# Constants packed into wide arrays, weight folding after the decay stage, zero rows and expert weights issued with the head stage

## The edit

- The constants are laid side by side in a few wide arrays: `pack_a` for the decay stage, `pack_b` for the later stages, `pack_rows` and `pack_spots` for the token embedding. The two count rows, before broadcast from one row to 111 partitions by the transfer, now come written out for 128 partitions in one array. Sixteen transfers are left of the 47.
- The pixel tiles and the pads are loaded with 112 rows in place of 111.
- `rest_in` is split: the decay stage waits for `decay_in` (masks and `pack_a`), the end of the decay stage for `heads_in` (`pack_b` and pads).
- The folding of gains and shifts moves to the end of the decay stage: the matmuls stand ahead of the tail tile's on TensorE, in other PSUM banks, VectorE's additions behind the tail, and the scaling goes from GpSimd to ScalarE.
- The zero rows and the first layer's up weights are issued when the decay stage is done, ahead of the down weights; before, they followed the constants.

```diff
-        first_loads = [(count[:], a["c_count"].partition_broadcast(R)), (ident[:], a["c_ident"]),
-                       (rootcount[:], a["c_rootcount"].partition_broadcast(R))]
-        tok_loads = [(gsh[:], a["gsh"]), (bsh[:], a["bsh"])]
+        first_loads = [(ident[:], a["c_ident"]), (counts[:], a["c_counts"])]
+        tok_loads = [(pack_spots[:], a["pack_spots"])]
         tok_loads += [(wsh[:, s], a["wsh"][:, s]) for s in range(5)]
-        tok_loads += [(roles[:], a["c_roles"]), (clsrow[:], a["cls_tok"]), (tokbias[:], a["tok_bias"])]
-        rest_loads = [
-            (w_a[:], a["L0_attn_W_qkv"].rearrange("(c p) n -> p c n", p=KD)), (bqk_a[:], a["attn_bqk"]),
...
+        tok_loads += [(pack_rows[:], a["pack_rows"])]
+        decay_loads = [(masks[:], a["c_masks"]), (pack_a[:], a["pack_a"])]
+        heads_loads = [(pack_b[:], a["pack_b"])]
         for p in range(2):
...
+            heads_loads += [(qkpad[p][:], a["c_pads"]), (vone[p][:], a["c_vone"])]
...
-            for dst, src in rest_loads:
-                sp.dma_start(dst, src).then_inc(rest_in, 16)
-
-
-            sp.wait_ge(zero_set, 1)
-            for l in range(2):
-                sp.dma_start(xs[l].rearrange("(b p) d -> p b d", p=BLK),
-                             xb[:].unsqueeze(1).to_broadcast((BLK, BLOCKS[l], D))).then_inc(zero_filled, 16)
+            for dst, src in decay_loads:
+                sp.dma_start(dst, src).then_inc(decay_in, 16)
+            for dst, src in heads_loads:
+                sp.dma_start(dst, src).then_inc(heads_in, 16)
...
             sp.wait_ge(etok_done, TC)
             sp.wait_ge(tokrow_mm, 1)
-            load_w1(0)
             sp.wait_ge(A["h1_done"], TILES)
             for p in range(2):
                 sp.wait_ge(x_in[p], 16 * (PAIRS + 1))
+            sp.wait_ge(zero_set, 1)
+            for l in range(2):
+                sp.dma_start(xs[l].rearrange("(b p) d -> p b d", p=BLK),
+                             xb[:].unsqueeze(1).to_broadcast((BLK, BLOCKS[l], D))).then_inc(zero_filled, 16)
+            load_w1(0)
             load_w2(0)
...
             def load_pixels(p, t):
-                at = slice(t * R, (t + 1) * R) if isinstance(t, int) else bass.ds(t * R, R)
+                at = slice(t * RP, (t + 1) * RP) if isinstance(t, int) else bass.ds(t * RP, RP)
                 act.dma_start(xin[p][:], a["x"][at, :]).then_inc(x_in[p], 16)
...
+            def fold(l):
+                w = W[l]
+                act.wait_ge(shift_mm, l + 1)
+                for c in range(2):
+                    nc.scalar.activation(w["qkv"][0:KD, c], w["qkv"][0:KD, c], ACT.Copy, scale=w["gain"][:, c:c + 1]
+                                         ).then_inc(gain_folded, 1)
...
-            act.wait_ge(rest_in, REST_IN)
...
             decay_attention(tail())
+            act.wait_ge(heads_in, HEADS_IN)
+            fold(0)
+            fold(1)
...
-            dve.wait_ge(rest_in, REST_IN)
+            dve.wait_ge(decay_in, DECAY_IN)
...
             decay_attention(tail(), previous=pair(PAIRS - 1))
+            dve.wait_ge(heads_in, HEADS_IN)
+            sinks_scaled = st.did(V.tensor_scalar(sinks, sinks, HD ** 0.5, None, ALU.mult))
+            st.after(sinks_scaled)
...
+            for l in range(2):
+                dve.wait_ge(shift_mm, l + 1)
+                V.tensor_tensor(W[l]["qkv"][KD:KB, 0, 0:2 * D], ps[l][KD:KB, 0, 0:2 * D], W[l]["bqkv"][KD:KB, 0:2 * D],
+                                ALU.add).then_inc(bias_folded, 1)
...
-            pe.wait_ge(rest_in, REST_IN)
+            pe.wait_ge(decay_in, DECAY_IN)
             pe.wait_ge(masks_cast, 4)
-            fold(0)
-            fold(1)
-            pe.wait_ge(bias_folded, 4)
-            pe.wait_ge(gain_folded, 4)
             tokens(pair(0))
             with pe.Fori(0, PAIRS - 1) as i:
                 decay_attention(pair(i), pair_after(i))
             decay_attention(pair(PAIRS - 1), tail())
+            pe.wait_ge(heads_in, HEADS_IN)
+            pe.wait_ge(A["h0_done"], TILES)
+            fold(0)
+            fold(1)
             decay_attention(tail())
+            pe.wait_ge(bias_folded, 4)
+            pe.wait_ge(gain_folded, 4)
             heads(0)
...
-    tokens = np.pad(tokens, ((0, 2 * (PAIRS + 1) * R - T), (0, 0)))
+    tokens = np.pad(tokens, ((0, 2 * (PAIRS + 1) * R - T), (0, 0))).reshape(2 * (PAIRS + 1), R, KT)
+    tokens = np.pad(tokens, ((0, 0), (0, RP - R), (0, 0))).reshape(-1, KT)
```

More of the change, by code:

```diff
@@ L29 @@
 K1 = R + 1
+RP = R + 1
 KB = KD + 1
@@ L50 @@
 PER_PASS = (8,)
+PACK_A = 2 * 3 * D + 4 + D + R
+PACK_LAYER = 2 * 3 * D + 3 * D + 2 + 2 + 2 * D + 2 * EXPERTS + D
+PACK_B = 2 * HD + 2 * PACK_LAYER + 2 + 2 + HC + 1 + 2 * EXPERTS + EXPERTS * EXPERTS + TILES + FILLS + max(BLOCKS)
+PACK_ROWS = 2 * R + 2 * D
 def rows(t):
@@ L85, in build @@
         ident = sb("ident", [128, 128])
+        pack_a = sb("pack_a", [128, PACK_A])
+        pack_b = sb("pack_b", [128, PACK_B])
+        room_a, room_b = Room(pack_a[:]), Room(pack_b[:])
+        pack_rows = sb("pack_rows", [1, PACK_ROWS])
+        room_rows = Room(pack_rows[:])
+        pack_spots = sb("pack_spots", [TP, 2, 5, TC])
         identb = sb("identb", [K1, K1], BF16)
@@ L89, in build @@
         causal_k = sb("causal_k", [K1, HC, R], BF16)
-        decay = sb("decay", [R, R])
         w2 = sb("w2", [128, FB, EXPERTS, D])
         w2_room = Room(w2[:].rearrange("p b e n -> p (b e n)"))
-        count = w2_room.take([R, KT])
-        rootcount = w2_room.take([R, KT])
+        counts = w2_room.take([128, 2, KT])
+        count, rootcount = counts[0:R, 0], counts[0:R, 1]
         w1 = sb("w1", [128, 2, EXPERTS, FF])
         wsh = w1[0:TP].rearrange("p c e n -> p (c e n)")[:, 0:5 * TC * D].rearrange("p (s c d) -> p s c d", s=5, c=TC)
-        gsh = sb("gsh", [TP, 5, TC])
-        bsh = sb("bsh", [TP, 5, TC])
+        gsh, bsh = pack_spots[:, 0], pack_spots[:, 1]
         etok = w2_room.take([TP, TC, D])
-        clsrow = sb("clsrow", [1, D])
-        tokbias = sb("tokbias", [1, D])
+        roles = room_rows.take([1, 2, R])
+        clsrow = room_rows.take([1, D])
+        tokbias = room_rows.take([1, D])
         tokrow = sb("tokrow", [1, D])
-        roles = sb("roles", [1, 2, R])
         base = sb("base", [R, D])
[L109 to L113, removed]
+        w_a = room_a.take([KD, 2, 3 * D])
+        bqk_a = room_a.take([KD, 4])
+        bv_a = room_a.take([R, D])
+        decay = room_a.take([R, R])
+        ropecos = room_b.take([R, HD])
+        ropesin = room_b.take([R, HD])
         W = []
@@ L116, in build @@
             W.append(dict(
[L117 to L121, removed]
-            ))
[L123 to L127, removed]
+                qkv=room_b.take([KB, 2, 3 * D]), bqkv=room_b.take([KB, 3 * D]),
+                gain=room_b.take([KD, 2]), shift=room_b.take([KD, 2]),
+                proj=room_b.take([KB, 2, D]),
+                gate=room_b.take([KD, 2, EXPERTS]),
+                b2=room_b.take([EXPERTS, D]),
+            ))
+        gain2 = room_b.take([KD, 2])
+        shift2 = room_b.take([KD, 2])
+        sinks = room_b.take([128, HC])
+        rezero = room_b.take([R, 1])
+        bs = room_b.take([R, 2, EXPERTS])
+        earlier = room_b.take([R, EXPERTS, EXPERTS])
+        valid = room_b.take([R, TILES])
+        fills = room_b.take([R, FILLS])
+        blockno = room_b.take([1, max(BLOCKS)])
         h = sb("h", [R, TILES, D])
@@ L138, in build @@
         gates = sb("gates", [R, TILES, EXPERTS])
-        earlier = sb("earlier", [R, EXPERTS, EXPERTS])
         e_store = sb("e_store", [128, 2 * H * R])
@@ L151, in build @@
         gatesT = sb("gatesT", [EXPERTS, T])
-        valid = sb("valid", [R, TILES])
         below = sb("below", [R, R], BF16)
         ones = sb("ones", [R, R], BF16)
-        fills = sb("fills", [R, FILLS])
-        blockno = sb("blockno", [1, max(BLOCKS)])
         keep = sb("keep", [R, TILES, EXPERTS], BF16)
@@ L185, in slots @@
             return [sb(f"{name}_{p}", shape, dt) for p in range(2)]
-        xin = [w2_room.take([R, KT]) for _ in range(2)]
+        xin = [w2_room.take([RP, KT]) for _ in range(2)]
         zin = [w2_room.take([R, KT]) for _ in range(2)]
@@ L199, in build @@
         rot2 = [x.take([R, 2 * H, HD]) for x in rooms1]
-        qkpad = slots("qkpad", [R, 2, H, HP])
+        qkpad = slots("qkpad", [RP, 2, H, HP])
         vone = slots("vone", [K1, H, HP])
@@ L220, in build @@
         tok_in = sem("tok_in")
-        rest_in = sem("rest_in")
+        decay_in = sem("decay_in")
+        heads_in = sem("heads_in")
         etok_done = sem("etok_done")
@@ L334, in build @@
-        rest_loads = [
-            (w_a[:], a["L0_attn_W_qkv"].rearrange("(c p) n -> p c n", p=KD)), (bqk_a[:], a["attn_bqk"]),
-            (bv_a[:], a["attn_bv"].partition_broadcast(R)), (decay[:], a["c_decay"]), (masks[:], a["c_masks"])]
+        tok_loads += [(pack_rows[:], a["pack_rows"])]
```

(65 more changed lines are left out.)

## What the kernel has to compute

```python
h = tok(x, ln_weight, ln_bias, proj_weight, proj_bias)   # 16x16 patches of 5 shifted copies, layer norm, projection
h = concat([cls_tok, h])                                  # 32 x 37 x 192
n = layernorm(h); q, k, v = split(n @ W_qkv + b_qkv)
h = h + (q @ k.T / sqrt(192) * M) @ v                     # M[i, j] = 0.99 ** (i - j) for i >= j, else 0
n = layernorm(layernorm(h)) * ln1_g + ln1_b
q, k, v = heads(n @ qkv_w + qkv_b)                        # 12 heads of 16
x = n0 + softmax(q @ k.T / 4) @ v @ proj_w + proj_b       # n0 = layernorm(h); h = h + this block
y = sum over the top 2 of 8 experts of gate * (gelu(xn @ w1 + b1) @ w2 + b2)   # hidden 768
# second layer: rotary q and k, causal mask, a sink column in the softmax, then the top-1 expert of 8
```

## The kernel as it stood

| | |
|---|---|
| time, median of 3 | 877.99 us |
| profiled execution's own time | 882.5 us |
| span of the profile | 880.7 us |
| mean granted TensorE clock | 0.818 of full speed |
| TensorE matmul busy | 600.2 us (68%) |
| VectorE busy | 333.7 us (38%) |
| ScalarE busy | 209.1 us (24%) |
| GpSimd busy | 176.3 us (20%) |
| moved by DMA | 51.39 MB, mean 58 GB/s |

### One profiled run, no edit

One profiled execution on the slowest core, in us unless ns is written; L12 is line 12 of the kernel. 1 busy time (PEld: TensorE's weight loads), 2 busy tenths in 40 slices (PEclk: granted clock), 3 DMA queues, 4 the chain that ended last, 5 costly groups with the idle time before them and its releaser, 6 DMA issues.

```text
span 880.7 us, 12614 instructions
## 1 busy us (share of the span) xinstructions
PE 600.2 (68%) x4406; PEld 476.9 (54%) x4407; DVE 333.7 (38%) x888; ACT 209.1 (24%) x430; POOL 176.3 (20%) x168
## 2 busy tenths in 40 slices
PE   0170676878699986408999996009999763999920
PEld 0130366767477765306777775007787552777720
DVE  0260155664356544302333332334656441233310
ACT  0000021110044444003444441004343210444400
POOL 0100333332101110660000001851111014000051
PEclk9995698776599995558999999559999655999975
DMA  6532971010340000121111110249400001111111
GB/s 130 132 109 56 276 162 45 23 46 13 88 129 2 1 1 1 38 47 32 36 36 36 36 36 27 51 89 240 133 1 2 1 7 45 31 36 36 31 35 58
DMA packets 49744, 51.39 MB, mean 58 GB/s; under 512 B 11564, under 2 KB 42528, under 8 KB 49706
## 3 DMA queue, kind: packets, MB, share of 16 engines
q1 hardware_dynamic: 39892, 40.20, 17.4%
q0 software_dynamic: 8448, 5.59, 2.8%
q10 hardware_dynamic: 1368, 5.12, 1.6%
HBM read 38.67 MB, written 12.09 MB: 58 GB/s over the span
## 4 chain that ended last, share of the span: by engine, by line
PE 59%; POOL 11%; SPq 10%; DMA 6%; DVE 6%; issue 6%; ACT 1%; POOLq 0%; DVEq 0%; ACTq 0%
PE pm L1138 27%; PE ps L1138 22%; SPq L362 6%; PE pm L1141 5%; POOL xs L639 5%; POOL w L646 5%; PE ps L1141 5%; SPq L360 3%; DMA w<-in_x 3%; DMA xs<-xall,slot 1%; DMA w<-ys,slot 1%; POOL small L575 1%; ACT qT L428 0%; DMA xb<-xs 0%; ACT vone L428 0%
## 5 line engine op out<-in xcount | busy, mean ns | idle before, releaser
L1138 PE MATMUL ps<-w,xbT 97*128 (+1 forms) x344 | 123.1, 501 | 1.8 <-DVE xbT L1025 0.9
L646 POOL DMA_INDIRECT w<-ys,slot x33 | 46.1, 1396 | 269.4 <-DMA ys<-scratch 259.9
L536 ACT ACTIVATE e_store<-ps 128x384 f32<-128x384 f32 x86 | 42.2, 491 | 219.1 <-PE ps L1138 219.1
L1138 PE MATMUL pm<-w,scratch 128*128 x516 | 91.1, 326 | 2.3 <-DVE scratch L1030 2.3
L1138 PEld LDWEIGHTS ps<-w,xbT 97*128 97x128 f32 (+1 forms) x344 | 63.9, 196 | 39.7 <-issue 6.8
L1138 PEld LDWEIGHTS pm<-w,scratch 128*128 128x128 f32 x516 | 82.9, 190 | 3.3 <-issue 2.7
L1141 PE MATMUL pm<-ident,xn 111*96 111x111 f32 (+1 forms) x66 | 13.5, 291 | 68.7 <-DVE xn L788 50.7
L428 ACT ACTIVATE xnT<-pm 96x222 f32<-96x222 f32 (+1 forms) x33 | 11.3, 341 | 187.8 <-PE pm L1141 187.8
L639 POOL DMA_INDIRECT xs<-xall,slot x33 | 44.9, 1360 | 54.8 <-DVE slot L976 45.3
L536 ACT ACT_TABLE_LOAD x43 | 55.2, 1283 | 1.0 <-issue 0.2
L1138 PE MATMUL pm<-qkv,xnT 96*111 96x384 f32 (+7 forms) x176 | 50.7, 433 | 0.9 <-ACT xnT L428 0.9
(11 more groups left out here) (169 smaller groups left out, 1018.3 us busy)
## 6 DMA issues: line engine op xcount, KB each, us to landing
w<-in_w SPq DMA_DIRECT2D x4, 2304.0 KB
w<-in_w SPq DMA_DIRECT2D x12, 768.0 KB
w<-in_x ACTq DMA_DIRECT2D x12, 416.2 KB
xb<-xs SPq DMA_DIRECT2D x43, 96.0 KB, 1.9
ys<-scratch SPq DMA_DIRECT2D x43, 96.0 KB, 1.6
w<-in_wsh SPq DMA_DIRECT2D x5, 720.0 KB
xs<-xb SPq DMA_DIRECT2D x1, 2496.0 KB, 9.7
xs<-xb SPq DMA_DIRECT2D x1, 1632.0 KB, 15.1
```

Of the source, the lines that this page charges most:

```text
L536: nc.scalar.activation(hb[:, half * HALF:(half + 1) * HALF], ps[0][:, half, 0:HALF], ACT.Gelu).then_inc(m["gelu_done"], 1)
L646: nc.gpsimd.indirect_dma_start(out=back[0:rows(t), j, t, :], out_offset=None, in_=ys[l], in_offset=at).then_inc(back_in[t], 16)
L1138: return nc.tensor.matmul(dst, lhsT, rhs, start=first, stop=last, skip_group_check=True)
```

## Forecast, written ahead of the run

The prediction took the kernel before its first pass to be bound by loading constants, not arithmetic. Its sum was 878 - 50 (start) - 12 (decay passes) + 6 (given back) = 822 us, 8 times in 10 between 802 and 840.

## Measured

The kernel now needs 5.9% less time.

The changed kernel takes 822.95 us (median of 4 runs, 820.44 to 826.8) against 877.08 us for the kernel before, measured again beside it: ratio 0.9405, 95% interval 0.9327 to 0.9483, so faster by about 6%. The profiled execution took 826.8 us, the longest of the four; its span is 825.0 us at a mean granted clock of 0.824.

What follows compares the result with a forecast made beforehand.

Steps and rivals of the forecast that it cites:

- 50 us off for the start: Start, before the first pass over tiles: waits for constants, folds and first arrays shrink or go, about 50 us gained.
- The main mechanism: Start: the kernel is bound by the loading of constants, not by arithmetic, before its first pass over tiles.
- 25.6 for the wait for the last small constants: Start: VectorE's 25.6 us idle until the block numbers land goes, as the decay stage waits only for masks and one wide array.
- 11 for the folds: Start: two folds, 6.5 us of matmuls and 6.8 us of GpSimd scaling partly overlapped, leave it, worth about 11 us.
- 13 for the first arrays: Start: counts as full 128-partition rows, token weights still behind, gain 13 us of VectorE's 36.7 us first wait.
- the split of the wait: Start: the decay stage waits only for masks and one wide array, landing during the bias row, so 25.6 us go.
- The 28 GB/s: Decay passes: rate read from pixel waits of 14.98 and 12.64 us, 416 KB each.
- 12 us in the decay passes: Decay passes: 112 rows and moved traffic shorten two pixel waits; 12 of 27.6 us counted as gained.
- 6 us given back at the tail: Tail: shift matmuls ahead of the tail tile's and VectorE's bias-row additions before the last statistics cost 6 us.
- the 13 MB hide under the heads: Head stage: zero rows and both expert weights need 44 us at 307 GB/s and should hide under it.
- The rival, a late scatter at 887 us: Heads: the 13 MB run far slower, scatters wait some 65 us, time 887 us; chance of any slower result 0.02.

## Looking back

### Why the prediction came out right, and where its reasons did not hold

The forecast was 822 us and the kernel takes 822.95. The sum took 50 us off for the start and 12 for the decay passes, and gave 6 back at the tail. In the traces these became 54.0, 11.7 and 1.0 us, and 9.0 us were lost from the heads on, for which the sum had nothing. The main mechanism, constants that hold back the start, was right, and that is where the gain is. That the errors of 4, 5 and 9 us cancel to within 1 us is luck.

**The main cause is the start.** The first token products come at 47.77 us in place of 101.77, and these 54.0 us are about the whole net gain (822.95 against 877.08 us). The prediction had 50, as 25.6 for the wait for the last small constants, 11 for the folds and 13 for the first arrays. Splitting the wait and moving the folds, with all 47 transfers left as they were, brought 38.9 us of it (first token products at 62.86 us); the forecast for that part was 25.6 + 11 = 36.6. Moving the folds alone is worth 10.7 us there: put back ahead of the first pass in the changed kernel they moved the token products to 58.50 us.

**One part was credited to the wrong thing: the split of the wait.** The prediction said the 25.6 us go because the decay stage waits for less. With the constants packed in full rows everything has landed by then anyway: the changed kernel with the folds at the start, which waits for all constants there, begins the folds at 47.37 us with no wait for a transfer. Either the split or the packing in full rows removes this wait, and the change has both.

**The step that was mis-sized: 13 us for the first arrays; it is 15 to 17.5, and not the counts' alone.** The base row, made from the bias row, was copied at 63.4 us before and at 45.8 us after. The prediction gave this to the counts, now 128 rows of 128 partitions; VectorE's wait for them did fall by 26.4 us (36.7 to 10.3), but the bias row had to wait for `pack_rows`, issued behind the token weights, which landed at 29.44 us. The counts put back as two broadcasts to 111 partitions moved the token products to 64.46 us (837.84 us in all), but the pixel tiles put back to 111 rows did the same, 63.77 us (834.03 us in all), and with both at 111, in the kernel with only split wait and late folds, they came at 62.86 us. The two do not add: each of them alone holds the start back by 15 to 17 us, and only both together set it free. What ends last differs: with the counts back `pack_rows` landed only at 44.95 us; with the pixels back they landed at 41.10 us, and VectorE, which takes them first, began the token weights only at 48.15 us. No run has full rows with the 47 transfers, so that fewer transfers by themselves shorten the start is not shown; with one 111-row load left they did not.

**What a 111-row load does is seen where it runs nearly alone.** Before, two pixel loads in the window from 118 to 137 us (40 slices). Up to about 124 us other traffic fills the engines; behind it the pixels are nearly alone:

```profile
DMA  9999999999952111121111111211111211110000
GB/s 207 207 207 207 188 213 272 239 220 194 196 137 66 57 73 73 81 89 73 73 81 81 81 73 73 81 81 81 73 81 73 89 73 73 81 40 16 0 0 0
```

After, the same with 112 rows, in the window from 60 to 100 us:

```profile
DMA  0000000059930000000000000000005991000000
GB/s 0 0 0 0 0 0 0 0 119 380 288 89 0 0 0 0 0 0 0 0 0 0 0 0 0 0 0 0 0 0 123 369 311 58 0 0 0 0 0 0
```

The two 111-row loads move at 73 to 89 GB/s together, with one to two tenths of the 16 engines busy, 112 rows at up to 380 GB/s with over nine tenths busy. The 28 GB/s that the prediction read for one load is its 416 KB over the whole wait, though two loads were under way and other traffic filled the first microseconds. The Trainium skill, page "DMA: Bandwidth & Descriptors", section "Why a DMA increments its semaphore by 16 and not by 1", gives the rule: a transfer runs on the largest number of engines, 16 at most, that divides the outermost sizes of both its sides, which makes 3 engines for 111 rows and 16 for 112. The trace agrees: 3 of 16 is 0.19 of the engines, and the page's figure of about 27 GiB/s for an engine (section "Specifications") gives an estimate of 87 GB/s for three, where the trace shows 73 to 89.

At the start the constants on the other queue are loaded beside them. There the first pixels, which made a wait of about 13 us with little traffic in the decay stage (13.38 and 12.97 us), landed at 41.10 us when only they had 111 rows. That their few engines also carried a share of the constants would explain it; no trace shows the engines one by one. The same page, section "Issuing engines are not separate DMA queues", says that transfers of all issuing engines run on the same 16 and interleave. This case agrees: a 112-row load on ScalarE's queue landed after 11.4 us beside the zero rows and up weights on SyncE's queue, and after 4.1 us without them.

**Right in size, wrong in cause: 12 us in the decay passes.** They fell by 11.7 us (120.89 to 109.17). The prediction took the two waits for pixels in the chain, 14.98 and 12.64 us, and counted 12 of these 27.6 us as gained through 112 rows and the moved traffic. The step that failed is to price a wait by its length in the chain. The changed kernel with 111 pixel rows again shows waits of 13.38 and 12.97 us and its passes take 105.50 us; the changed kernel with only the folds at the start has 112 rows, no such wait and TensorE as long busy (86.37 against 85.92 us), and its passes take 105.25 us. So these 26 us of waits cost nothing. Nor does the traffic alone: with 112 rows, zero rows and up weights put back beside the passes leave them at 109.14 us. With only the wait split and the folds late, at 111 rows and with all 47 transfers, it does matter: 128.42 us with it and 113.65 us without, half of it TensorE's longer busy time (98.20 against 90.67 us). So slow pixels or neighbouring traffic alone lengthened nothing here, and both together did. The changed kernel with both put back was not run, so how much of the 11.7 us they make is open. Of these 4.4 us are TensorE's: it was busy 94.11 us in the passes before and 89.69 after with the same instructions, at a granted clock of 0.79 and 0.82.

**Too large: 6 us given back at the tail.** It is 1.0 us (14.06 to 15.08; with the folds at the start it is 14.06 again). The price itself is there: the shift matmuls stand in the chain with 4.04 us, where some 2 us of normalising stood before. But the tail's own matmuls right behind them ran at a granted clock of 1.00, where before they ran at 0.50, TensorE having been busy 0.77 of the 4.37 us ahead of them before and 4.60 of 6.31 us after. The same 20 took 2.25 in place of 4.14 us. Before, then after:

```profile
227.37 4.14 PE pm L1138 x20
158.91 4.04 PE ps L1136 x16
163.59 2.25 PE pm L1136 x20
```

With the counts alone put back the shift matmuls took 5.73 us and the tail 16.78 us, so the price lies between 1.0 and 2.7 us in these traces.

**Right: the 13 MB hide under the heads.** The rival, a late scatter at 887 us, did not come about. GpSimd's idle time before the scatters is 45.3 us in both traces, ended by VectorE's slots each time and by no transfer. With the folds at the start and the same moved traffic the part from the heads on took 644.09 us in the trace, against 643.98 before.

**Not foreseen: 9.0 us more from the heads to the end.** It is TensorE's clock in the profiled execution. TensorE is 9.95 us longer busy with the same work; over the first 26 us of the heads the granted clock is 0.65, against 0.89 before. It is no price of the late folds or the moved traffic: the changed kernel with 111 pixel rows, which has both, took 645.84 us for this part, before it was 643.98. Only the changed kernel and the one with the early traffic, which start at nearly the same time (47.77 and 46.50 us), have 652 to 653 us, and the clock of their first 26 us is 0.65 and 0.59, of all others 0.86 to 0.89. These are single executions: the other three of the changed kernel took 3.3 to 6.4 us less than the traced one, and their stretches are not known. What moves the clock there, and whether the change does it, is open.

### What to carry to other kernels

Look at the outermost size of every load before counting transfers: here 111 rows in place of 112 slowed a load four to five times and, at the start, what waited behind it, and one such load left, counts or pixels, was enough to lose the 15 to 17 us. Undo the parts of a change one by one before you believe their sum: here the split wait and the packing in full rows remove the same 25.6 us, and 112 rows and quiet queues seem to protect the same passes. A wait in the chain is a place to look and not a price: 26 us of waits for pixels stood in a stage of 105.50 us that took 105.25 us without them.

### What the runs showed of the hardware that was not expected

- One row of padding, 111 to 112, took the pixel loads from 73 to 89 GB/s (two together) to as much as 380 GB/s. That the same 111 rows hold the start back by 15 to 17 us was not foreseen.
- A 111-row load on ScalarE's queue, issued at 1.36 us, landed at 41.10 us behind the constants of SyncE's queue; with 112 rows VectorE's first wait took 10.3 us and ended with the counts.
- TensorE's granted clock moves between its two levels within a stage. A group of eight matmuls in the first heads took 2.14 us at a granted clock of 1.00, the upper level (2.4 GHz), in the changed kernel with 111 pixel rows and 4.11 us at 0.50, the lower (1.2 GHz), in the changed one:

```profile
193.01 2.14 PE pm L1136 x8
```

```profile
181.39 4.11 PE pm L1136 x8
```

Ahead of these, in the tail, TensorE was busy 7.86 us of about 15.1 in both kernels and had run at 0.89 and 0.93. That does not tell the two apart, so the profiled span carries some 5 to 9 us (an estimate from the 5.7 us by which the first heads grew and the 9.0 us of the whole part) that no line of the kernel explains.
